# Recommendation tower: ten small tables selected by halves of the batch, eight of the second halves moved between the Gram matmuls

### What is the reference?

```python
e = jnp.stack([tbl_0[ids[:, 0]], ..., tbl_25[ids[:, 25]]], axis=1)          # 512 x 26 x 128
combined = jnp.concatenate([dense[:, None, :], e], axis=1)                  # 512 x 27 x 128
inter = jnp.einsum('bfd,bgd->bfg', combined, combined)[:, TRIU_I, TRIU_J]   # 351 pairs
h = jnp.concatenate([dense, inter, dense], axis=1)                          # 512 x 607
h = jnp.maximum(h @ W_top1 + b_top1, 0.0)                                   # 512 x 512
h = jnp.maximum(h @ W_top2 + b_top2, 0.0)                                   # 512 x 256
y = h @ W_top3
```

### What does the change do?

- The work on a selected table is cut into two units, one for each half of the batch (256 samples). Twenty units run in this order: both halves of tables 0 and 1, the first halves of tables 2 to 9 (these twelve are called early), then the second halves of tables 2 to 9.
- The eight late units stand between the Gram products and layers of blocks 0 and 1, which use the first half of the samples alone. Blocks 2 and 3 come after all of them.
- The two terms of tables 2 to 9 stay in SBUF in eight places; the staging buffers of the raw tables go from three to two, the one-hot matrices become a ring of three at half the width, the ids a ring of four.
- Each unit has 8 + 8 matmuls of 256 columns. VectorE makes six chunks of eight for the early units and seven for the late ones.
- Late units share one PSUM bank. ScalarE alone does the bias and ReLU of blocks 0 and 1; three more of the early feature copies are on VectorE. The transposes of the early stage are six in place of eight. The load of `w1_pairs` reuses the staging buffer.

```diff
+HB = BATCH // 2
+FULL = 2
+UNITS = [(i, half) for i in range(FULL) for half in range(2)]
+UNITS += [(i, 0) for i in range(FULL, SEL)]
+EARLY = len(UNITS)
+UNITS += [(i, 1) for i in range(FULL, SEL)]
+UNIT_OF = {unit: u for u, unit in enumerate(UNITS)}
+PLACES = SEL - FULL
+RING_ONEHOT, RING_IDS = 3, 4
+K_DVE = [6 if u < EARLY else 7 for u in range(len(UNITS))]
+STEPS = [2 if half == 0 else 1 for _, half in UNITS]
...
-TRANSPOSES_AT = {i: i - 2 for i in range(2, SEL)}
-DENSE_AFTER = 6
-ON_VECTOR = (9, 11, 13, 14)
+TRANSPOSES_AT = {3: 0, 4: 1, 6: 2, 7: 3, 9: 4, 10: 5}
+SUM_AFTER = 5
+ON_VECTOR = (1, 3, 5, 9, 11, 13, 14)
...
+            for i in range(2, SEL):
+                sp.wait_ge(lo_done, 2 * (i - 1))
+                sp.dma_start(sel_tbl[i % 2], sel_tbl_d[i]).then_inc(sel_tbl_in[i], 16)
+                unit_ids(UNIT_OF[i, 0])
...
+            def select(u):
+                i, half = UNITS[u]
+                place, matrix = i % PLACES, onehot[u % RING_ONEHOT]
+                if u >= EARLY:
+                    if u > EARLY:
+                        pe.wait_ge(sel_feat, u)
+                elif u >= 4:
+                    pe.wait_ge(sel_feat, u - 3)
+                if u == 0:
                     pe.wait_ge(first_half_hi, 1)
-                else:
+                elif half == 0:
                     pe.wait_ge(hi_done, i + 1)
-                if i >= 3:
-                    pe.wait_ge(sel_feat, i - 2)
                 for k in range(KSEL):
-                    if i == 0 and k == HALF:
+                    if u == 0 and k == HALF:
                         pe.wait_ge(hi_done, 1)
-                    if k < K_DVE[i]:
-                        pe.wait_ge(onehot_dve, 2 * i + (1 if k < K_STEP[i] else 2))
+                    if k < K_DVE[u]:
+                        in_first = STEPS[u] == 2 and k < K_DVE[u] // 2
+                        pe.wait_ge(onehot_dve, steps_up_to(u) - in_first)
                     else:
-                        pe.wait_ge(onehot_act, i + 1)
-                    nc.tensor.matmul(ps_sel[i], tbl_hi[i % 2][:, k, :], onehot[i % 2][:, k, :],
-                                     start=(k == 0), stop=False)
+                        pe.wait_ge(onehot_act, u + 1)
+                    nc.tensor.matmul(ps_unit[u], tbl_hi[place][:, k, :], matrix[:, k, :], start=(k == 0), stop=False)
                 for k in range(KSEL):
-                    pe.wait_ge(lo_done, 2 * i + 1 + k // HALF)
-                    last = nc.tensor.matmul(ps_sel[i], tbl_lo[i % 2][:, k, :], onehot[i % 2][:, k, :],
+                    if half == 0:
+                        pe.wait_ge(lo_done, 2 * i + 1 + k // HALF)
+                    last = nc.tensor.matmul(ps_unit[u], tbl_lo[place][:, k, :], matrix[:, k, :],
                                             start=False, stop=(k == KSEL - 1))
                 last.then_inc(sel_psum, 1)
-                if i == DENSE_AFTER:
-                    pe.wait_ge(w1_dense_sum, 1)
-                    hidden1_dense(0)
-            transposes(8)
-            pe.wait_ge(sel_feat, SEL)
+            for u in range(EARLY):
+                if u in TRANSPOSES_AT:
+                    pe.wait_ge(ident_in, 16)
+                    transposes(TRANSPOSES_AT[u])
+                select(u)
+            pe.wait_ge(sel_feat, EARLY)
             pe.wait_ge(dense_feat, 1)
-            for n in range(8):
+            for n in range(4):
                 gram(n)
-            transposes(9)
+            transposes(6)
+            select(12)
+            gram(4)
+            gram(5)
+            select(13)
+            transposes(7)
+            gram(6)
+            select(14)
+            gram(7)
+            pe.wait_ge(w1_dense_sum, 1)
+            hidden1_dense(0)
             pe.wait_ge(w1_in, 16)
             hidden1_pairs(0)
-            gram(8)
+            select(15)
+            transposes(8)
+            select(16)
+            select(17)
             pe.wait_ge(w2_in, 16)
             hidden2(0)
+            transposes(9)
+            select(18)
+            select(19)
             transposes(10)
+            pe.wait_ge(sel_feat, len(UNITS))
+            gram(8)
             gram(9)
-            transposes(11)
             gram(10)
             hidden1_dense(1)
             hidden1_pairs(1)
+            transposes(11)
             gram(11)
+            hidden2(1)
             transposes(12)
-            hidden2(1)
+            gram(12)
             transposes(13)
-            gram(12)
             gram(13)
             hidden1_dense(2)
             hidden1_pairs(2)
             transposes(14)
             gram(14)
-            hidden2(2)
             transposes(15)
             gram(15)
+            hidden2(2)
             hidden1_dense(3)
             hidden1_pairs(3)
             pe.wait_ge(w3_in, 32)
...
+            for u in range(EARLY):
+                i, half = UNITS[u]
+                if half == 0:
+                    split(i)
+                if u == 0:
+                    act.wait_ge(row_id_set, 1)
+                matrix(u)
+                if u:
+                    selected_features(u - 1)
+                if TRANSPOSES_AT.get(u, 1) not in ON_VECTOR:
+                    wide_features(TRANSPOSES_AT[u])
+                if u == 1:
                     act.wait_ge(dense_in, 16)
...
+            matrix(13)
+            wide_features(6)
+            tails_of(0, 0)
+            selected_features(12)
+            matrix(14)
+            selected_features(13)
+            wide_features(7)
+            heads_of(0, 0)
+            selected_features(14)
+            matrix(15)
+            matrix(16)
+            tails_of(1, 0)
+            selected_features(15)
             wide_features(8)
+            matrix(17)
+            heads_of(1, 0)
             act.wait_ge(b1_in, 16)
-            tails_of(0, 0)
-            heads_of(0, 0)
-            tails_of(1, 0)
             hidden1(0)
-            heads_of(1, 0)
+            selected_features(16)
+            matrix(18)
+            selected_features(17)
+            matrix(19)
+            selected_features(18)
+            selected_features(19)
             wide_features(10)
             hidden1(1)
-            wide_features(12)
...
+            for u in range(EARLY):
+                i, half = UNITS[u]
+                if half == 0:
+                    matrix(u, 0, K_DVE[u] // 2)
+                    dve.wait_ge(hi_done, i + 1)
+                    second_term(i, 0)
+                    matrix(u, K_DVE[u] // 2, K_DVE[u])
+                    second_term(i, 1)
+                else:
+                    matrix(u, 0, K_DVE[u])
+                if u == SUM_AFTER:
                     dve.wait_ge(w1_dense_in, 16)
                     nc.vector.tensor_tensor(w1_dense[:], w1_dense2[:, 0, :], w1_dense2[:, 1, :],
                                             ALU.add).then_inc(w1_dense_sum, 1)
+                if TRANSPOSES_AT.get(u, 0) in ON_VECTOR:
+                    wide_features(TRANSPOSES_AT[u])
+            matrix(12, 0, K_DVE[12])
+            matrix(13, 0, K_DVE[13])
+            tails_of(0, 0)
+            matrix(14, 0, K_DVE[14])
+            heads_of(0, 0)
+            matrix(15, 0, K_DVE[15])
+            matrix(16, 0, K_DVE[16])
+            tails_of(1, 0)
+            matrix(17, 0, K_DVE[17])
+            heads_of(1, 0)
+            matrix(18, 0, K_DVE[18])
             dve.wait_ge(w3_in, 32)
-            tails_of(0, 0)
-            heads_of(0, 0)
+            output(0)
             wide_features(9)
-            tails_of(1, 0)
-            hidden1(0)
-            heads_of(1, 0)
```

More of the change, by code:

```diff
@@ L45, with steps_up_to @@
 WARM_UP = 5
-K_DVE = [6] * SEL
-K_STEP = [k // 2 for k in K_DVE]
+HB = BATCH // 2
[9 more added lines that the diff above has]
+STEPS = [2 if half == 0 else 1 for _, half in UNITS]
+def steps_up_to(u):
+    return sum(STEPS[:u + 1])
 WIDE = len(GATHERED)
@@ L77, in gram_place, with transposes_bank, bank_before @@
     return c % 2, quarter * GROUPS, GROUPS, Q
+def transposes_bank(n):
+    return n % 2 if n >= 3 * QUARTERS else 0
+def bank_before(n):
+    return n - 2 if n > 3 * QUARTERS + 1 else n - 1
 def wide_of(n):
@@ L122, in build @@
         idx = sb("idx", [P, BLOCKS * GATHERS], I32)
-        sel_ids = sb("sel_ids", [P, SEL, BATCH], I32)
+        sel_ids = [sb(f"sel_ids{i}", [P, HB], I32) for i in range(RING_IDS)]
         row_id = sb("row_id", [P, KSEL])
         ident = sb("ident", [P, P])
[L126 to L130, removed]
+        stage = sb("stage", [P, 2, KSEL * D])
+        sel_tbl = [stage[:, i, :].rearrange("p (k d) -> p k d", d=D) for i in range(2)]
+        w1_pairs = stage[:].rearrange("p a (k h) -> p (a k) h", h=HID1)
+        tbl_hi = [sb(f"tbl_hi{i}", [P, KSEL, D], F32R) for i in range(PLACES)]
+        tbl_lo = [sb(f"tbl_lo{i}", [P, KSEL, D], F32R) for i in range(PLACES)]
+        onehot = [sb(f"onehot{i}", [P, KSEL, HB], F32R) for i in range(RING_ONEHOT)]
+        distance = sb("distance", [P, 2, HB])
```

(149 more changed lines are left out.)

96 lines of the change are left out of this document (22 added, 74 removed).

### What did one profiled run look like?

How to read it: one execution, slowest core, us unless ns; L and a number is a source line. 1 busy time by engine, 2 the same in 40 slices (tenths; PEclk the granted TensorE clock), 3 DMA queues, 4 the chain that set the end, 5 groups by cost and what they waited for, 6 DMA issues and landing times. The chain is left out here.

```text
span 114.2 us, 3391 instructions
## 1 busy us (share of the span) xinstructions
PE 95.8 (84%) x1452; PEld 79.4 (70%) x1452; DVE 75.0 (66%) x139; ACT 68.1 (60%) x145; POOL 63.8 (56%) x69
## 2 busy tenths in 40 slices
PE   5835999989889799999995476999999778873991
PEld 4514788868668588886674366998998777762970
DVE  1199989999999999997001951848219931898021
ACT  4088969999999997995301935372026902586200
POOL 0768777767777786777767777776770000000000
PEclk9995589999999999999999955799999999999999
DMA  1799979668485579912221322221131000000000
GB/s 45 225 369 377 380 225 390 172 253 263 143 304 169 208 255 371 339 49 55 66 52 46 78 52 52 55 60 52 50 70 29 0 6 0 0 6 0 0 0 1
DMA packets 6526, 15.03 MB, mean 132 GB/s; under 512 B 1776, under 2 KB 2288, under 8 KB 6384
## 3 DMA queue, kind: packets, MB, share of 16 engines
q1 hardware_dynamic: 4464, 10.63, 26.3%
q0 software_dynamic: 2048, 4.20, 13.1%
HBM read 14.82 MB, written 0.00 MB: 130 GB/s over the span
## 5 line engine op out<-in xcount | busy, mean ns | idle before, releaser
L278 POOL DMA_INDIRECT rows<-in_tables,idx x64 | 63.3, 989 | 19.5 <-issue 19.2
L563 DVE TENSOR_TENSOR onehot<-sel_ids,ps_gram 128x1536 fp32r<-128x1536 int32 x20 | 34.9, 1745 | 2.9 <-DMA sel_ids<-in_sel_ids 2.5
L368 PE MATMUL ps_gram<-onehot,tbl_hi 128*128 128x512 f32 x80 | 23.6, 427 | 5.4 <-DVE onehot L563 5.3
L368 PEld LDWEIGHTS ps_gram<-onehot,tbl_hi 128*128 128x128 f32 x80 | 14.5, 197 | 10.8 <-DVE onehot L563 6.0
L372 PE MATMUL ps_gram<-onehot,tbl_lo 128*128 128x512 f32 x80 | 21.2, 410 | 0.0
L308 PE MATMUL ps_gram<-feat 128*32 128x27 f32 x1024 | 14.8, 199 | 7.1 <-issue 4.4
L308 PEld LDWEIGHTS ps_gram<-feat 128*32 128x32 f32 x1024 | 12.5, 115 | 10.0 <-issue 6.0
L372 PEld LDWEIGHTS ps_gram<-onehot,tbl_lo 128*128 128x128 f32 x80 | 16.2, 202 | 3.7
L325 PE MATMUL ps_l<-pairs,w_pairs 128*128 128x128 f32 x128 | 16.3, 289 | 2.5 <-DVE pairs L226 2.5
L325 PEld LDWEIGHTS ps_l<-pairs,w_pairs 128*128 128x128 f32 x128 | 15.9, 205 | 2.9 <-DVE pairs L226 2.9
L219 DVE COPY pairs<-ps_gram 32x128 f32<-32x128 f32 (+2 forms) x36 | 9.9, 275 | 9.9 <-PE ps_gram L308 9.3
(11 more groups left out here) (30 smaller groups left out, 57.9 us busy)
## 6 DMA issues: line engine op xcount, KB each, us to landing
sel_tbl<-in_sel_tbl SPq DMA_DIRECT2D x9, 512.0 KB, 3.6
sel_ids<-in_sel_ids SPq DMA_DIRECT2D x10, 256.0 KB, 4.6
rows<-in_tables,idx POOLq DMA_INDIRECT x64, 3.2
w_pairs<-in_w_pairs SPq DMA_DIRECT2D x1, 1024.0 KB, 6.2
sel_tbl<-in_sel_tbl SPq DMA_DIRECT2D x2, 256.0 KB, 4.6
w_dense<-in_w_dense SPq DMA_DIRECT2D x1, 512.0 KB, 4.4
w<-in_w SPq DMA_DIRECT2D x1, 512.0 KB, 6.9
dense_t<-in_dense_t SPq DMA_DIRECT2D x1, 256.0 KB, 6.6
```

What stands on the lines that cost most here:

```text
L278: pool.indirect_dma_start(out=rows[c % 2][:, n, :], out_offset=None, in_=tables_d, in_offset=bass.IndirectOffsetOnAxis(ap=idx[:, col:col + ...
L368: nc.tensor.matmul(ps_sel[i], tbl_hi[i % 2][:, k, :], onehot[i % 2][:, k, :], start=(k == 0), stop=False)
L563: nc.vector.tensor_tensor(onehot[i % 2][:, k0:k1, :], sel_ids[:, i, :].unsqueeze(1).to_broadcast(shape), row_number_ps[:, k0:k1].unsqueeze ...
```

### What were the times without the change?

| | |
|---|---|
| median of 3 runs (lowest, highest) | 116.41 us (114.95, 116.97) |
| the profiled execution: its time | 116.02 us |
| its span in the trace | 114.2 us |
| TensorE matmul busy | 95.8 us, 84% |
| TensorE weight load busy (overlaps the matmuls) | 79.4 us, 70% |
| VectorE busy | 75.0 us, 66% |
| ScalarE busy | 68.1 us, 60% |
| GpSimd busy (the gathers) | 63.8 us, 56% |
| mean granted TensorE clock | 0.939 |

### What was expected?

TensorE was taken to bound both stages. Blocks 0 and 1 hand over at 47 + 13 + 17 + 4 = 81 us, 2.5 us later; the remaining 36 us loses 1.7 us: 117.2 us, between 112 and 122.

### Did it help?

The kernel now needs 25.1% more time.

The changed kernel takes 144.62 us (median of 4 runs, 144.32 to 145.49) against 116.63 us for the kernel before on the same chip: ratio 1.2514, 95% interval 1.2352 to 1.2676. It is 28 us slower. The profiled execution of the changed kernel has a span of 142.4 us against 114.2 us.

The account below looks back on a forecast made before the run.

Parts of the forecast that it names:

- 17 us more TensorE work: Behind the first stage: eight late units at 14.7 us, plus three transposes and the first dense product at 2.5 us.
- the handover: Where blocks 0 and 1 give way to blocks 2 and 3: expected at 81 us in place of 78.5.
- TensorE bounds both stages: TensorE nearly solid to about 56 us, level with VectorE; from 56.8 to 78.5 us about 13 us of work.
- a table every 3.1 to 3.9 us: First stage: a two-place staging ring, 3.6 us for a table to land, then two splits, set this pace.
- The first stage ends at 47 us: With second halves of eight tables moved out, the first stage was to end about 9 us earlier.
- A late unit is 1.84 us, eight are 14.7 us: Second halves behind the first stage: 0.115 us per matmul at half the columns, from 0.229 us at 512.
- Half of the gaps will be filled: Behind the first stage, from 56.8 to 78.5 us before: of near 9 us of gaps and low clock, half stays.
- The rest is as before, less 1.7 us: After blocks 0 and 1 hand over: 36 us as before, less 1.7 us for tighter order of blocks 2 and 3.

### Why was the prediction wrong?

The prediction was 117.2 us (112 to 122): a first stage 9 us shorter, against 17 us more TensorE work behind it and half of 9 us of gaps filled. The measured time is 144.6 us. By the profile the 27 us between them are three terms: 3.4 us by which the first stage ends late, 10.1 us from there to the handover (the Gram product of the second quarter of block 2, blocks counted from 0), and 13.9 us behind the handover.

- **TensorE bounds both stages: right in part behind the first Gram product, wrong ahead of it.** With 13 of 16 matmuls of each late unit left out, 12.5 us of matmuls, the time fell by 8.1 us, so about two thirds of that work were on the path there. In the changed first stage TensorE waits 11.6 us for VectorE's one-hot chunks. VectorE was level with it before (9.8 to 10.0 us busy of each 10 from 20 to 50 us), and its work on a table's two terms doesn't halve with the samples: the split took 13.7 us before and after. The prediction had that pace right: it expected a table every 3.1 to 3.9 us, and the eight first halves came every 3.8 us on average, where a whole table had taken 4.7.
- **The first stage ends at 47 us: 50.4 us, 3.4 us off.** The place of the ids in the queue isn't the cause: issued earlier, they gave 0.3 us, and the wait moved to the table's load and first term. What causes it stays open. More than 4 us wasn't to be had in the order of before in any case: with the second halves left out altogether, the kernel before started its first Gram product 4.0 us earlier and took 115.2 us, the same time. The gathered rows then held TensorE in two places, and that limit isn't in the prediction's sum; the changed kernel got 6.5 us, with six transposes in the stage in place of nine.
- **A late unit is 1.84 us, eight are 14.7 us: near.** A unit's matmuls take 2.0 us at full clock, those of eight 16 us, 1.3 us more. A low-term matmul of 256 columns steps in 0.120 us, one of 512 in 0.229 us. The Trainium skill, "TensorE: Matmul & The Clock Gate", section "Wait — 56ns, not 53.3ns?", gives a step of columns over 2.4 GHz plus about 2.5 ns, which would be 0.109 and 0.216 us; both traces lie 6 to 10% above it, and the measurement decides.
- **Half of the gaps will be filled: wrong, they grew.** Between the first Gram product and block 1's dense product lie 23.6 us before and 47.4 us after. By the steps at full clock 14.6 us of the first and 32.7 us of the second are work (the added part is eight units of 2.0 us, two more transposes net and a dense product), so gaps and low clock went from 9.0 to 14.7 us. Of these some 13 us lie ahead of the handover, where the prediction had 4; that is the failed term. The list of waits puts 5.2 us on the issue of long runs of Gram products, which was 4.4 us before, and 4.1 us on ScalarE's copies out of the shared bank and VectorE's matrices. The clock adds to it: one late unit took 3.7 us where others took 2.0. With the ids issued earlier, a trace with the same waits and issue gaps had this stretch 3.0 us shorter, at a granted clock of 0.96 in place of 0.89, so about 3 us of it go with the clock. The handover came at 94.5 us in place of 81, and 10.1 us of that arose here.
- **The rest is as before, less 1.7 us: wrong, and the largest miss, 13.9 us.** From the handover to the end of the span it took 47.9 us, where the prediction had 34.0. With the order of blocks 2 and 3 put back, and a second transpose bank one transpose earlier, the kernel took 135.9 us, 8.8 us less, 7.9 us of it between block 1's dense product and the last product. In the new order ScalarE empties the pairs of block 2 (two groups of 2.1 us) before it copies the transposed rows that the next Gram product waits for, and the second layer of block 2 behind the last Gram product delays VectorE's last pair copies. The prediction gives no working for the 1.7 us that it takes off: it names the tighter order, and not where the copies stand in the lists of the other two engines. Some 6 us of this term are no part of the order: the assumed 1.7 us, 1.4 us up to block 1's dense product (an issue gap of 2.0 us, less a transpose), 1.3 us more at the output, and 1.7 us that stay with the old order too. Of these 1.4 us are the last pairs product: 5.2 us (131.07 to 136.23) at a granted clock of 0.72, in place of 3.8 us at 1.00; with the old order put back it took 5.4 us at 0.72.

**The main cause.** Cutting eight tables in halves makes each dearer than it was: on average 3.8 us for the first half and, with all units ahead of the Gram products, 2.7 us for the second, where the whole took 4.7 us. In that order the first Gram product starts at 72.2 us in place of 56.8, 15.4 us later, and the kernel takes 144.1 us, as much as woven (144.6). The prediction's terms for the same had 14.7 us of late units against 9 us gained, 5.7 us. With the new order of blocks 2 and 3 undone too the kernel takes 138.7 us, 22 us over the kernel before, with the halves and what they bring in buffers and banks. The remaining 6 to 9 us of the 28 are the new order of blocks 2 and 3. And there was little or nothing to win on the other side, since the kernel before without these halves takes 115.2 us. How the 22 us divide between the halves as such and the two staging buffers or the one bank of the late units is not shown.

**A step that makes a half cost more than half.** The ScalarE instruction that takes the distance of the ids from the row number, for its one-hot chunks, takes 505 ns for 256 columns, and 722 ns for 512 columns in the kernel before. The Trainium skill, "VectorE: DVE Perf Modes", section "The TRN2 errata — SBUF-src ops pay a fixed extra latency per instruction", says that each instruction pays a fixed latency that small tiles pay more often; the trace agrees, with 70% of the time for half the columns.

What stays open: whether three staging buffers or a second bank for the late units would win back part of the 15.4 us by which the first Gram product comes later with all units ahead of it (not tried), and how much of the second stretch, beyond the 3 us above, is the clock.

### What carries over to other kernels?

Before work is moved out of a stage, ask what the stage does when that work is gone at no price: leaving it out in the old kernel costs one experiment, and here it showed no gain clear of the noise (ratio 0.9997, 0.984 to 1.015). Count what doesn't shrink with the piece (a split by table, a fixed cost per instruction, one shared bank), and add both pieces up against the whole. When one engine's list is made tighter, read the lists of the engines that feed it at the same place; one copy behind two groups of others held TensorE for 2.6 us, and with the order of the last two blocks put back the kernel took 8.8 us less.

### What did the runs show of the hardware that was not expected?

- TensorE's issue stalled in long runs of the 27-column Gram products, for 3.2 us after 244 matmuls at 53.8 us and for 2.0 us after 168 at 95.5 us, with nothing that the profile shows to wait for. The kernel before has it too (4.4 us in three gaps, 128 matmuls apart). After the first of these gaps one late unit took 3.7 us in place of 2.0; the granted clock was 0.78 from 50 to 60 us and 0.50 from 56 to 62.
- A gather took 2.4 us to land where the core's DMA engines moved 66 GB/s (44 to 48 us, in the kernel before with the halves left out) and up to 6.3 us beside the loads of tables and weights (33 to 40 us, 304 GB/s).
